# Two of sixteen weight windows as split products of high and low parts

**Profiler page.** How to read it: one execution, slowest core, us unless ns; L and a number is a source line. 1 busy time by engine, 2 the same in 40 slices (tenths; PEclk the granted TensorE clock), 3 DMA queues, 4 the chain that set the end, 5 groups by cost and what they waited for, 6 DMA issues and landing times.

```text
span 151.7 us, 2884 instructions
## 1 busy us (share of the span) xinstructions
PE 145.2 (96%) x938; PEld 131.3 (87%) x938; DVE 78.2 (52%) x175; ACT 44.8 (30%) x106; POOL 57.3 (38%) x102
## 2 busy tenths in 40 slices
PE   6999799999999999999999999999999999999990
PEld 5698689999898999999899998999898989898660
DVE  2655604549185366443842663556255525656831
ACT  3176801741055115220532153013202220314300
POOL 3000104302862393048504841487249026930400
PEclk9999999999999999999999999999999999999997
DMA  3999999969993767183918572758025011500322
GB/s 74 373 395 386 409 401 414 410 216 363 425 401 122 272 179 305 17 327 108 367 36 311 181 295 75 298 158 331 0 114 162 0 52 64 167 2 0 140 71 69
DMA packets 9055, 32.21 MB, mean 212 GB/s; under 512 B 1296, under 2 KB 1616, under 8 KB 6992
## 3 DMA queue, kind: packets, MB, share of 16 engines
q1 hardware_dynamic: 6160, 23.82, 42.2%
q0 software_dynamic: 2400, 7.87, 14.7%
q10 hardware_dynamic: 480, 0.33, 0.7%
HBM read 27.82 MB, written 4.19 MB: 211 GB/s over the span
## 4 chain that ended last, share of the span: by engine, by line
PE 84%; DMA 6%; DVE 3%; SPq 3%; issue 1%; ACT 0%; ACTq 0%
PE PA L486 45%; PE PB L525 8%; PE PB L526 8%; PE PB L527 8%; DMA w_raw<-x 6%; PE PB L536 4%; SPq L224 2%; PE PB L545 2%; PE PB L544 2%; PE PB L476 1%; DVE o_tok L730 1%; PE PA L436 1%; PE PA L525 1%; PE PA L527 1%; PE PA L526 1%
## 5 line engine op out<-in xcount | busy, mean ns | idle before, releaser
L486 PE MATMUL PA<-xx,w_raw 128*128 x512 | 71.2, 297 | 0.8 <-ACT xx L354 0.8
L486 PEld LDWEIGHTS PA<-xx,w_raw 128*128 128x128 f32 x512 | 69.2, 191 | 2.9 <-issue 1.2
L309 POOL DMA_INDIRECT out<-o_tok,rows x14 | 16.1, 1148 | 48.9 <-DVE o_tok L730 48.6
L690 DVE TENSOR_TENSOR xx<-PA,xx 128x256 f32 (+4 forms) x32 | 15.4, 481 | 30.7 <-PE PA L486 30.5
L304 POOL CAST a_parts<-a_slots 128x128 fp32r x64 | 21.8, 386 | 8.7 <-issue 8.7
L525 PE MATMUL PB<-w_hi,own 128*128 128x512 f32 x56 | 22.0, 393 | 0.0
L526 PE MATMUL PB<-w_lo,own 128*128 128x512 f32 x56 | 21.9, 391 | 0.0
L527 PE MATMUL PB<-w_hi,own 128*128 128x512 f32 x56 | 21.8, 389 | 0.0
L294 POOL DMA_INDIRECT b_raw<-lora_b,lora_rows x16 | 16.4, 1026 | 4.6 <-issue 4.6
L730 DVE TENSOR_TENSOR o_tok<-PB,bias_sb 128x512 f32<-128x512 f32 x14 | 9.6, 686 | 14.8 <-PE PB L545 14.7
L376 ACT ACTIVATE h_low<-PB 64x256 f32<-64x256 f32 x8 | 3.0, 381 | 46.7 <-PE PB L536 46.7
(11 more groups left out here) (98 smaller groups left out, 118.3 us busy)
## 6 DMA issues: line engine op xcount, KB each, us to landing
w_raw<-weights SPq DMA_DIRECT2D x15, 1024.0 KB, 6.1
w_raw<-x SPq DMA_DIRECT2D x7, 512.0 KB, 7.0
w_raw<-weights SPq DMA_DIRECT2D x4, 256.0 KB, 5.6
w_raw<-w SPq DMA_DIRECT2D x1, 1024.0 KB, 10.6
w_raw<-lora_a SPq DMA_DIRECT2D x1, 1024.0 KB, 12.8
w_raw<-x SPq DMA_DIRECT2D x2, 256.0 KB, 9.1
bias_sb<-bias SPq DMA_DIRECT2D x1, 256.0 KB, 13.5
b_raw<-lora_b,lora_rows POOLq DMA_INDIRECT x16, 5.5
```

The costliest lines, as they stand in the source:

```text
L309: pool.indirect_dma_start(out, bass.IndirectOffsetOnAxis(ap=rows[:, t:t + 1], axis=0), o_tok[:, t % NO, :], None).then_inc(o_out[t % NO], 16)
L486: return pe.matmul(banks(ob // 2)[:, ob % 2, 0:n], w_raw[:, item(v) % NW, c, P * ob:P * ob + P], xx[:, c, bass.ds(at, n)], start=(c == 0), ...
L690: dve.tensor_tensor(xx[:, obs, bass.ds(to, n)], banks(h)[:, :, 0:n], xx[:, obs, bass.ds(at, n)], ALU.add)\
```

**Timings so far.**

| what | value |
|---|---|
| median of 3 runs | 153.38 us (153.2 to 153.47) |
| the profiled execution, its own time | 153.56 us |
| span of its profile | 151.7 us |
| PE busy | 145.2 us (96%) |
| DVE busy | 78.2 us (52%) |
| POOL busy | 57.3 us (38%) |
| ACT busy | 44.8 us (30%) |
| granted TensorE clock, mean | 0.994 |
| chain that ended last | PE 84%, DMA 6%, DVE 3%, SP's queue 3% |

**Task.**

```python
def layer0(x, ids, weight):               # weight: 16 x 512 x 512
    return x + einsum('bsi,boi->bso', x, weight[ids])

def layer1(x, slots, W, b, lora_As, lora_Bs):
    base = einsum('bti,oi->bto', x, W) + b
    h = einsum('bti,bir->btr', x, lora_As[slots])
    return x + base + 2.0 * einsum('btr,bro->bto', h, lora_Bs[slots])
```

**Change tried.** Windows 1 and 3 (of 0 to 15) are computed from high and low parts. ScalarE rounds the window's weights (`win_hi`, in four column blocks) and its columns of `x`; VectorE takes the differences. Each float32 product becomes two float32r products: the high weights with the high and low columns side by side (2n columns, n = 224 in window 1, 192 in window 3), and the low weights with the high columns (n columns). The two halves of the result lie side by side in PSUM, and `take_x1_parts` adds them one after the other. The room comes from elsewhere: four weight slots instead of five (the first one now also stages `x`, and the load for window 2 is moved behind the ones of bias and mask), one buffer for the dealt rows of `lora_a`, and four scratch tiles that share memory with others.

```diff
-NW, NB, NO = 5, 4, 3
-STAGE = 1
+NW, NB, NO = 4, 4, 3
+IN_PARTS = (1, 3)
...
-        a_parts = sb("a_parts", [P, 2, C, 2, 2, HALF], f32r)
+        a_parts = sb("a_parts", [P, C, 2, 2, HALF], f32r)
+        win_hi = sb("win_hi", [P, C, D], f32r)
+        win_lo = sb("win_lo", [P, C, D], f32r)
...
+        def parts_of(v, h):
+            return own[:, (v - 1) // 2 % 2, :, h, 0:widest(v) * T]
...
             def free_slot(i):
-                if STAGE <= i < NW:
-                    sp.wait_ge(x_turned, C * (i - STAGE) + C)
+                if i < NW:
+                    sp.wait_ge(x_turned, C * i + C)
...
-                elif i >= NW:
+                elif in_parts(window_of(i - NW)):
+                    sp.wait_ge(win_lo_ready, C * nth_split(window_of(i - NW)))
+                else:
                     sp.wait_ge(mm_half, 2 * window_of(i - NW) + 2)
...
             sp.dma_start(w_raw[:, A_ITEM % NW, :, :], lora_a.rearrange("(g p) d -> p g d", p=P)).then_inc(w_in[A_ITEM % NW], 16)
-            adapter_in(2)
             sp.dma_start(bias_sb[:, :], bias).then_inc(s_bias, 16)
             sp.dma_start(cst[:, MASK:IDENT], consts[:, MASK:IDENT]).then_inc(s_mask, 16)
             redo = redo_count(sp)
-            for v in range(3, NA):
+            for v in range(2, NA):
                 adapter_in(v)
...
             def deal_a(g):
-                if g >= 2:
-                    pool.wait_ge(h_done, g - 1)
+                if g >= 1:
+                    pool.wait_ge(h_done, g)
...
+            def split_window(v, ob):
+                obs = slice(P * ob, P * ob + P)
+                act.wait_ge(w_in[item(v) % NW], 16 * (item(v) // NW) + 16)
+                if v > IN_PARTS[0]:
+                    act.wait_ge(mm_half, 2 * v - 3 + ob // 2)
+                act.activation(win_hi[:, :, obs], w_raw[:, item(v) % NW, :, obs], ACT.Copy).then_inc(win_hi_ready, 1)
+
+            def split_window_x(v, at):
+                have_ranks(act, ranks_for(v))
+                act.activation(parts_of(v, 0), xx[:, :, bass.ds(at, widest(v) * T)], ACT.Copy).then_inc(win_x_hi_ready, 1)
...
+            def window_in_parts(v):
+                n, hi, lo = widest(v) * T, win_hi, win_lo
+                pe.wait_ge(win_x_lo_ready, nth_split(v))
+                xs = own[:, (v - 1) // 2 % 2, :, :, 0:n]
+
+                def both_with_high(ob, c):
+                    to = PA[:, ob, 0:2 * n].rearrange("p (h t) -> p h t", h=2)
+                    return pe.matmul(to, hi[:, c, P * ob:P * ob + P], xs[:, c, :, :], start=(c == 0), stop=(c == C - 1))
+
+                def high_with_low(ob, c):
+                    return pe.matmul(PA[:, ob, 0:n], lo[:, c, P * ob:P * ob + P], xs[:, c, 0, :], start=False, stop=False)
+
                 for ob in range(C):
                     if v == LAG - 1 and ob >= 2:
                         turn_a(2 * ob - 4)
                         turn_a(2 * ob - 3)
                     if ob % 2 == 0:
                         pe.wait_ge(x1_ready, 2 * v + ob // 2 - 1)
-                    for c in range(C):
-                        mm = product(v, at, ob, c)
+                    pe.wait_ge(win_lo_ready, C * nth_split(v) - C + ob + 1)
+                    both_with_high(ob, 0)
+                    high_with_low(ob, 0)
+                    for c in range(1, C):
+                        high_with_low(ob, c)
+                        mm = both_with_high(ob, c)
                     if ob % 2 == 1:
                         mm.then_inc(mm_half, 1)
...
+            def take_x1_parts(v, h, to, at):
+                n, obs = widest(v) * T, slice(2 * h, 2 * h + 2)
+                dve.wait_ge(mm_half, 2 * v + h + 1)
+                dve.tensor_tensor(xx[:, obs, bass.ds(to, n)], banks(h)[:, :, 0:n], xx[:, obs, bass.ds(at, n)], ALU.add)\
+                    .then_inc(x1_part_ready, 1)
+                dve.wait_ge(x1_part_ready, 2 * nth_split(v) - 1 + h)
+                dve.tensor_tensor(xx[:, obs, bass.ds(to, n)], banks(h)[:, :, n:2 * n], xx[:, obs, bass.ds(to, n)], ALU.add)\
+                    .then_inc(x1_ready, 1)
+
+            def split_window(v, ob):
+                obs = slice(P * ob, P * ob + P)
+                dve.wait_ge(win_hi_ready, C * nth_split(v) - C + ob + 1)
+                dve.tensor_tensor(win_lo[:, :, obs], w_raw[:, item(v) % NW, :, obs], win_hi[:, :, obs], ALU.subtract)\
+                    .then_inc(win_lo_ready, 1)
...
                 if v >= LAG and v % 2 == 0:
                     split_own((v - LAG) // 2)
-                take_x1(v, 0, to[v % 4], at[v % 4])
+                if in_parts(v + 1):
+                    split_window_x(v + 1, at[v % 4 + 1])
+                    split_window(v + 1, 0)
+                    split_window(v + 1, 1)
+                take_half = take_x1_parts if in_parts(v) else take_x1
+                take_half(v, 0, to[v % 4], at[v % 4])
                 if v == LAG - 1:
                     split_w1(0)
                     split_w1(1)
-                take_x1(v, 1, to[v % 4], at[v % 4])
+                if in_parts(v + 1):
+                    split_window(v + 1, 2)
+                    split_window(v + 1, 3)
+                take_half(v, 1, to[v % 4], at[v % 4])
```

More of the change, by code:

```diff
@@ L50, with in_parts, nth_split @@
 RANK_BY_DVE = tuple(r for r in range(B // 2) if r // RANKS_AT_ONCE % 2 == 1 and r not in RANK_BY_POOL)
+IN_PARTS = (1, 3)
+def in_parts(v):
+    return v in IN_PARTS
+def nth_split(v):
+    return IN_PARTS.index(v) + 1
 def item(v):
@@ L85, in two_adapter_layers @@
         cst = sb("cst", [P, NCONST])
-        warm = sb("warm", [P, 2 * P])
         ident = cst[:, IDENT:IDENT + P]
@@ L96, in two_adapter_layers @@
         over = sb("over", [1, NA + 1])
-        ahead = sb("ahead", [B, 2, B])
+        ahead = eq2
         place = sb("place", [B, B])
@@ L119, in two_adapter_layers @@
         h_sum = sb("h_sum", [HALF, 2 * P])
-        h_all = sb("h_all", [HALF, 2 * P])
         h_own = sb("h_own", [HALF, 2 * P])
@@ L124, in two_adapter_layers @@
         o_tok = sb("o_tok", [P, NO, D])
+        warm = o_tok[:, NO - 1, 0:2 * P]
+        win_hi = sb("win_hi", [P, C, D], f32r)
+        win_lo = sb("win_lo", [P, C, D], f32r)
         PA = ctx.enter_context(nc.psum_tensor("PA", [P, C, D], f32))
@@ L150, in two_adapter_layers @@
         ranks_by_act, ranks_by_dve, ranks_by_pool = sem("ranks_by_act"), sem("ranks_by_dve"), sem("ranks_by_pool")
-        mm_half, x1_ready = sem("mm_half"), sem("x1_ready")
+        mm_half, x1_part_ready, x1_ready = sem("mm_half"), sem("x1_part_ready"), sem("x1_ready")
+        win_hi_ready, win_lo_ready = sem("win_hi_ready"), sem("win_lo_ready")
+        win_x_hi_ready, win_x_lo_ready = sem("win_x_hi_ready"), sem("win_x_lo_ready")
         own_hi_ready, own_lo_ready = sem("own_hi_ready"), sem("own_lo_ready")
@@ L170, in tile_in @@
         def tile_in(i):
-            return w_raw[:, STAGE + i // C, i % C, :]
+            return w_raw[:, i // C, i % C, :]
         def banks(h):
@@ L187, in x_piece @@
             i, n = PIECES[k]
-            return w_raw[:, STAGE + i // C, i % C:i % C + n, :]
+            return w_raw[:, i // C, i % C:i % C + n, :]
         def a_group(k):
@@ L192, in a_group, with have_ranks @@
             return by_slot, a_slots[:, P // R * k:P // R * k + P // R, :, 0, :], a_slots[:, P // R * k:P // R * k + P // R, :, 1, :]
+        def parts_of(v, h):
+            return own[:, (v - 1) // 2 % 2, :, h, 0:widest(v) * T]
+        def have_ranks(eng, need):
+            eng.wait_ge(ranks_by_act, need - up_to(need, RANK_BY_DVE) - up_to(need, RANK_BY_POOL))
+            eng.wait_ge(ranks_by_dve, up_to(need, RANK_BY_DVE))
+            eng.wait_ge(ranks_by_pool, up_to(need, RANK_BY_POOL))
         def pairs(h):
@@ L238, in adapter_in @@
                 a = sp.value_load(table[0:1, T_ADAPTER + v:T_ADAPTER + v + 1], min_val=0, max_val=NA - 1)
+                free_slot(i)
                 if v == 0:
@@ L243, in adapter_in @@
                     return
-                free_slot(i)
                 sp.dma_start(w_raw[:, i % NW, :, :], weights[bass.ds(a, 1), :, :, :]).then_inc(w_in[i % NW], 16)
@@ L303, in deal_a @@
                     of = a_slots[:, bass.ds(at[k] // R, 1), :, :, :]
-                    pool.tensor_copy(a_parts[:, g % 2, :, k // G, :, R * (k % G):R * (k % G) + R], of.rearrange("p s c h r -> p (s c) h r"))\
+                    pool.tensor_copy(a_parts[:, :, k // G, :, R * (k % G):R * (k % G) + R], of.rearrange("p s c h r -> p (s c) h r"))\
                         .then_inc(a_dealt, 1)
@@ L399, in _ @@
                         split_own((v - LAG) // 2)
+                    if in_parts(v + 1):
+                        at = load_values(act, f"from{v + 1}_", T_FROM + v + 1, 1, GAP * T, (GAP + B - 1) * T)
+                        split_window_x(v + 1, at[0])
+                        if v > 0:
+                            for ob in range(C):
+                                split_window(v + 1, ob)
                     if v == LAG - 1:
```

(35 more changed lines are left out.)

**Predicted.** TensorE, 96% busy, was taken to bound the kernel. Windows 1 and 3 would save 1.15 and 0.95 us, 2.1 in all, of which 1.3 us reaches `adapted(0)`: 152.1 us, range 151.3 to 153.8.

**Outcome.** New time over old: 1.0065, so slower.

The changed kernel takes 154.45 us (median of 11 runs, 153.97 to 155.53), the kernel before 153.47 us in the same comparison: a ratio of 1.0065, 95% interval 1.0046 to 1.0085, so about 1.0 us slower. The profiled execution took 154.22 us, its span 152.4 us; that is 0.66 us longer than the one profiled before.

The account below looks back on a forecast made before the run.

Parts of the forecast that it names:

- window 3's splits: On VectorE: about 3.7 us (four of 0.68, one of 0.95) before the low-rank sums can start, near 42.0 us.
- the later refills: The single A buffer is refilled in about 2.5 us, long before it is read again.
- The products: On TensorE, sixteen pairs make 4.9 us in window 1, about 4.25 in window 3: 1.15 and 0.95 us less.
- The wait at `base(0)`: VectorE's doubled addition (0.62 us) precedes the splits of A and `own`; `base(0)` starts some 0.7 us earlier, not 1.15.
- The low-rank sums: VectorE starts them near 42.0 us; 3.6 us to the first B split's end; `adapted(0)` near 45.6, 1.3 us gained.
- The load for window 2: It leaves near 24.9 us and lands after 6.1 us, at 31.0, just ahead of its use at 31.6.
- The forecast's way to the other side: Windows 1 and 3: float32r below 256 columns at float32's rate adds 3.2 + 2.8 us, about 159.4 us; slower 0.27.

**Why the prediction was wrong.**

The forecast was 152.1 us, 1.3 us faster; the kernel took 154.45 us, 1.0 us slower.

**The main cause.** Between 37 and 41 us VectorE subtracts the low parts for window 3, with both inputs in SBUF. At that time GpSimd copies the first rows of `lora_a` into `a_parts`, and each copy beside such a subtraction takes 0.7 to 1.0 us instead of 0.29. The eight copies take 4.93 us instead of 2.38, and TensorE, which needs them for the first low-rank product, stands idle for 1.37 us and takes 0.24 us longer over the products that follow. That is more than the split products had gained by then (0.4 us) and gain in window 3 (0.6), so the first tile's last products (`adapted(0)`) start 0.61 us later than before. With these eight copies moved to ScalarE and nothing else changed, the kernel takes 152.83 us, 0.9944 of the time of the kernel before (153.73 us). Five unread subtractions at that place cost 1.6 us more with both inputs in SBUF than with one in PSUM, which settles that the operands do it and not VectorE's busy time.

**The step that failed.** The forecast put window 3's splits down as VectorE time alone ("then come the splits of window 3 ... before VectorE can start the low-rank sums") and left the first low-rank product (`lora_h(0)`) nothing to wait for behind `base(0)`, the first tile's product with the shared matrix; it waited there for 1.37 us. The forecast looked at GpSimd only for the later refills of the single A buffer. Yet in the trace of the kernel before the eight copies end at 39.4 us, 1.3 us ahead of its use at 40.72: on an engine off the path there was little slack, and the added VectorE work fell right beside it. The same trace held the sign: the first copy, beside `own`'s split of two SBUF tensors, took 0.72 us where the other seven took 0.29.

**The products: right for window 1, too hopeful for window 3.** Window 1's pairs were put at 4.9 us and took 5.0; window 3's at 4.25 and took 4.6. The gain was put at 1.15 and 0.95 us, 2.1 in all; window 1 took 1.0 us less and window 3 0.6, 1.6 in all. TensorE's busy time fell by 2.0 us (145.2 to 143.2), but 0.8 us of that lies ahead of window 0, and idle stretches changed it too.

**The wait at `base(0)`: the right wait, half the gain.** The forecast had only some 0.7 us of window 1's gain come through there, since the doubled addition on VectorE stands ahead of the splits of A and of `own`. TensorE did wait there, 0.48 us. With window 1 alone in parts, the first low-rank product started 0.35 us earlier in the trace, and the time (153.68 against 153.73 us) shows no gain.

**The low-rank sums: not what came last.** The forecast had VectorE's sums and the first split of B release the first tile's last products, 1.3 us earlier than before. With the eight copies on ScalarE these products start 28.37 us after window 0's start (46.60 less 18.23) instead of 29.15 (46.88 less 17.73): 0.8 us earlier, and the measured gain is 0.9. VectorE had the split ready 1.1 us ahead of them, at 45.49 us; they followed window 3 on TensorE at once. So TensorE's own gains set the time, 0.2 us up to the first low-rank product and 0.6 in window 3, and even without the wait for GpSimd the forecast's gain was too large.

**The load for window 2: right.** It was to leave near 24.9 us and land just in time; it left at 25.02 us, and window 2 started right behind window 1. The single A buffer cost nothing that shows: the later refills were put at 2.5 us and take 3.5, but end 5 us and more ahead of their use.

**The forecast's way to the other side was not what happened.** It feared that float32r would run at float32's rate below 256 columns. A 224-column product took 0.10 us, where a plain float32 product of that width had taken 0.38.

What stays open: the cost of the four slots and the single A buffer was not timed by itself. It is bounded by the kernel that keeps both, makes the first eight copies on ScalarE and is still 0.9 us faster than before. The trace accounts for the 0.66 us between the two profiled executions, not for all of the 1.0 between the medians; the rest is about as large as the difference between the two medians of the kernel before, 153.47 and 153.73 us.

**What to carry to other kernels.**

When work is added to an engine that has room, look at what its neighbours do in the same microseconds: a VectorE instruction with two SBUF inputs and a GpSimd instruction that reads SBUF get in each other's way, and a short GpSimd job just ahead of TensorE's need becomes the last wait. Here the job took 4.93 us instead of 2.38. Put such a job on ScalarE (1.70 us here), or let VectorE take one input from PSUM (2.38 us beside five unread subtractions of that kind), before counting on the gain. And a gain ahead of a place where another engine's chain ends just in time is worth only the slack there and what that chain itself moves up: of the full microsecond that window 1's split products saved, 0.35 us came through when they stood alone.

**What the runs showed of the hardware.**

- A GpSimd copy of 128 x 128 takes 0.29 us alone or beside a VectorE instruction with one input in PSUM, and 0.75 us beside a 128 x 512 subtraction of two SBUF tensors. The subtraction pays too, though less: two of them took 1.47 us beside GpSimd's copies, and 1.28 us in the kernel whose copies ran on ScalarE.
- Eight such copies took 1.70 us on ScalarE and 2.38 us on GpSimd in the kernel before, where one of them was held up to 0.72 us; without that one's delay GpSimd would need some 1.95 us (an estimate from these numbers).
- From start to start, a float32r product of 224 columns took 0.10 us and one of 448 columns 0.21 us. One of 384 columns took 0.20 us beside a 192-column one, more than the 0.17 worked out along the line from 256 to 512; these runs don't tell why.
